# The relative bias copied from its SBUF table into the bias slot head by head, without the DRAM copy

### What does this kernel compute?

```python
def rel_pos_bias(n, w0, b0, g0, w1, b1, g1, w2, b2, dtype):
    pos = jnp.arange(-n + 1, n, dtype=dtype)[:, None]
    h = jax.nn.silu(ln(pos @ w0 + b0, g0))
    h = jax.nn.silu(ln(h @ w1 + b1, g1))
    h = h @ w2 + b2                      # (2n-1, 16)
    i = jnp.arange(n)
    idx = i[:, None] - i[None, :] + n - 1
    return jnp.transpose(h[idx], (2, 0, 1))   # (16, n, n), constant along diagonals
...
sim = einsum('bhid,bjd->bhij', q, k) * 8 + attn_bias   # a null column stands in front
sim = where(causal, -max, sim)
out = einsum('bhij,bjd->bhid', softmax(sim), v)
x = x + ln(out @ Wout, g_out)
```

### What does the change do?

The DRAM tensor, its semaphore and the two spreading transfers on ScalarE's queue are gone. SyncE's queue issues, at the two places where it loaded a slot, one transfer per head instead: from the one partition of `m_bias` that holds the head, 128 overlapping rows of 512 values, to the 128 partitions of the slot. VectorE's wait counts 16 transfers instead of one.

```diff
-        rel_bias = nc.dram_tensor("rel_bias", [2, HEADS, P, SEQ], F32, kind="Internal").ap()
...
             def relative_bias(l):
-                sp.wait_ge(rel_bias_out, 32)
-                sp.dma_start(bias[:, l], rel_bias[l].rearrange("h p c -> p h c")).then_inc(bias_in[l], 16)
+
+                sp.wait_ge(m_out_sb, 2)
+                for h in range(HEADS):
+                    skewed = bass.AP(m_bias, (2 * h + l) * (SEQ + P) + P - 1, [[2 * (SEQ + P), 1], [-1, P], [1, SEQ]])
+                    sp.dma_start(bias[:, l, h, :], skewed).then_inc(bias_in[l], 16)
...
-            def spread_relative(l):
-
-                skewed = bass.AP(m_bias, l * (SEQ + P) + P - 1, [[2 * (SEQ + P), HEADS], [-1, P], [1, SEQ]])
-                act.dma_start(rel_bias[l], skewed).then_inc(rel_bias_out, 16)
-
             for s in range(BEFORE_LOOP):
                 step(0, s)
-            act.wait_ge(m_out_sb, 2)
-            spread_relative(0)
             for layer in range(LAYERS - 1):
                 for s in range(BEFORE_LOOP, BEFORE_LOOP + STEPS):
                     step(layer, s)
-                    if (layer, s) == (0, 3):
-                        spread_relative(1)
...
-                        dve.wait_ge(bias_in[step.of_layer() - 1], 48)
+                        dve.wait_ge(bias_in[step.of_layer() - 1], 32 + 16 * HEADS)
```

More of the change, by code:

```diff
@@ L317, in build @@
             "warm_made", "down_in", "late_in", "m_shift_ready"))
-        attn_in, mask_in, rel_bias_out, out_done = (sem(n) for n in (
-            "attn_in", "mask_in", "rel_bias_out", "out_done"))
+        attn_in, mask_in, out_done = sem("attn_in"), sem("mask_in"), sem("out_done")
         bias_in = [sem("bias_in0"), sem("bias_in1")]
```

### Where does the old version spend its time?

One profiled execution on the slowest core, in us unless ns is written; L12 is line 12 of the kernel. 1 busy time (PEld: TensorE's weight loads), 2 busy tenths in 40 slices (PEclk: granted clock), 3 DMA queues, 4 the chain that ended last, 5 costly groups with the idle time before them and its releaser, 6 DMA issues.

```text
span 697.7 us, 13788 instructions
## 1 busy us (share of the span) xinstructions
PE 633.1 (91%) x4190; PEld 472.4 (68%) x4190; DVE 517.0 (74%) x1767; ACT 466.4 (67%) x1321; POOL 315.0 (45%) x372
## 2 busy tenths in 40 slices
PE   7987977988999999889899999999878989999996
PEld 3555645766776777667777777777655767777774
DVE  3664568866867767785887877877888888797763
ACT  1535544766777787675678678787667777868763
POOL 3223345334324244673664553544675575456200
PEclk8999967999999999986999999999999999999999
DMA  6900306987984100600000000000000000000000
GB/s 144 252 19 1 122 0 157 172 96 180 199 106 173 70 1 11 233 2 0 1 1 1 1 1 1 2 1 2 1 1 5 5 4 3 4 2 5 5 2 8
DMA packets 26920, 34.82 MB, mean 50 GB/s; under 512 B 4816, under 2 KB 15440, under 8 KB 26848
## 3 DMA queue, kind: packets, MB, share of 16 engines
q1 hardware_dynamic: 21424, 25.01, 11.2%
q10 hardware_dynamic: 5424, 8.93, 10.2%
HBM read 25.03 MB, written 8.91 MB: 49 GB/s over the span
## 4 chain that ended last, share of the span: by engine, by line
PE 65%; DVE 13%; issue 10%; ACT 9%; POOL 1%; SPq 1%; DMA 1%; DVEq 0%; POOLq 0%; ACTq 0%
PE bank L1200 51%; PE bank L1384 11%; ACT probs L681 3%; DVE probs L1014 2%; PE bank L1426 1%; ACT q_n L653 1%; DVE k_split L970 1%; ACT probs_t L695 1%; ACT o_t L672 1%; DVE o_t L1051 1%; DMA bias<-in_sw_up 1%; ACT q_stack L664 1%; DVE values L960 1%; DVE k_n L963 1%; DVE neg_max L1014 1%
## 5 line engine op out<-in xcount | busy, mean ns | idle before, releaser
L1014 DVE CUSTOM_DVE_ANT_0 probs<-bank,bias,neg_null 128x128 f32<-128x128 f32 (+3 forms) x384 | 202.4, 546 | 100.5 <-PE bank L1200 95.6
L681 ACT ACTIVATE probs<-probs,neg_max 128x128 f32<-128x128 f32 (+3 forms) x384 | 215.1, 563 | 84.5 <-DVE neg_max L1014 83.3
L1200 PE MATMUL bank<-keys,q_stack 128*128 128x128 f32 (+3 forms) x384 | 159.5, 426 | 10.8 <-issue 9.6
L695 ACT COPY probs_t<-bank 128x512 f32<-128x512 f32 (+2 forms) x216 | 110.7, 514 | 81.5 <-PE bank L1384 81.1
L1384 PE MATMUL bank<-ident,probs 128*128 128x128 f32 x960 | 155.9, 278 | 1.4 <-ACT probs_t L695 0.9
L1200 PE MATMUL bank<-probs_t,values 128*64 128x256 f32 x960 | 127.9, 396 | 13.2 <-DVE o_t L1051 9.0
L1384 PEld LDWEIGHTS bank<-ident,probs 128*128 128x128 f32 x960 | 118.2, 142 | 19.0 <-issue 1.7
L1200 PE MATMUL bank<-keys,q_ones 128*128 128x128 f32 (+3 forms) x384 | 123.3, 332 | 0.0
L1200 PEld LDWEIGHTS bank<-keys,q_stack 128*128 128x128 f32 x384 | 77.2, 201 | 40.2 <-issue 36.5
L1200 PEld LDWEIGHTS bank<-probs_t,values 128*64 128x64 f32 x960 | 61.9, 138 | 51.6 <-issue 22.7
L1200 PEld LDWEIGHTS bank<-keys,q_ones 128*128 128x128 f32 x384 | 77.1, 201 | 11.5 <-issue 11.5
(11 more groups left out here) (153 smaller groups left out, 900.8 us busy)
## 6 DMA issues: line engine op xcount, KB each, us to landing
rel_bias<-m_bias ACTq DMA_DIRECT2D x2, 4096.0 KB, 46.6
bias<-rel_bias SPq DMA_DIRECT2D x2, 4096.0 KB, 14.1
bias<-in_attn_bias SPq DMA_DIRECT2D x1, 4096.0 KB, 35.1
bias<-in_attn_bias SPq DMA_DIRECT2D x1, 3072.0 KB, 30.1
bias<-in_attn_bias SPq DMA_DIRECT2D x1, 2048.0 KB, 9.7
bias<-in_attn_bias SPq DMA_DIRECT2D x1, 1024.0 KB, 11.5
w_q<-in_w_q SPq DMA_DIRECT2D x1, 1024.0 KB, 5.5
x_res<-in_x SPq DMA_DIRECT2D x2, 256.0 KB, 6.7
```

Of the source, the lines that this page charges most:

```text
L681: act.activation(probs[:, i % RING, cols], probs[:, i % RING, cols], ACT.Exp, bias=neg_max[:, s % BATCH, h:h + 1], scale=-1.0, accum_out=s ...
L695: act.copy(probs_t[:, i % T_RING, 0:n * w], probs_t_bank[i % 2][:, 0:n * w]).then_inc(copied_scalar, 1)
L1014: dve.tensor_tensor_reduce(probs[:, i % RING, cols], scores_ps[i % 2][:, cols], part[:, h, :], -1.0, neg_null[:, s % BATCH, h:h + 1], ALU. ...
L1200: return pe.matmul(to, stationary, moving, start=start, stop=stop, skip_group_check=True)
```

### How long did it take before?

| | |
|---|---|
| time, median of 2 runs | 700.05 us (697.02 to 703.08) |
| profiled execution, own time | 699.52 us |
| its span | 697.7 us |
| PE busy | 633.1 us (91%) |
| VectorE busy | 517.0 us (74%) |
| ScalarE busy | 466.4 us (67%) |
| chain that ended last | PE 65%, DVE 13%, issue 10%, ACT 9%, DMA 1% |
| queue q1 (SyncE) | 21424 packets, 25.01 MB, 11.2% of 16 engines' span |
| queue q10 (ScalarE) | 5424 packets, 8.93 MB, 10.2% |
| HBM read, written | 25.03 MB, 8.91 MB |

### What was expected?

It took TensorE to bound the kernel around the change, with the loads hidden. Slot 0 full at 217.1 + 168 = 385 us, with VectorE still from 277, adds 108 us to 699: about 808 us, range 780 to 845.

### Did it help?

Run time went up by 12.9%.

The kernel takes 788.8 us (median of 11 runs, 785.42 to 795.02) against 699.25 us before (median of 10): the ratio is 1.129, with a 95% interval of 1.1245 to 1.1338. One more run of the new kernel, outside these 11, took 779.82 us. The ratios in this document leave out every run that was more than 1.5% above the fastest run of its kernel, so those of the experiments stand against the three fastest runs of the kernel before beside them (691.21 to 698.65 us) and not against the median given there. The profiled execution's span is 789.4 us against 697.7, so 91.7 us are to be explained.

A forecast was written before the change was run, and what follows sets the result against it.

The forecast's parts named there:

- Direction and mechanism: At the slot 0 load: single-partition reads with all engines make slot 0 late for layer 1; slower, chance 0.85.
- The room: Between slot 0 being free at 217.1 us and layer 1 wanting it at 276.7 us: 59.6 us.
- The mis-sized term: the rate: For the new transfers from the table into a slot: 25 GB/s, a quarter of 100 GB/s, so 168 us.
- Groups: At the source partitions of the table: they probably share their way out in groups, giving 25 GB/s.
- two bounds: For filling a slot: 42 us if the rate belongs to the DMA engines, 671 us if every partition has its own sixteenth.
- No second stall: At layer 2: slot 1 lands near 553 us, layer 2 starts near 595, so no wait unless a slot takes over 210.
- Taking the spreading copies away gives nothing: Beside layer 0's compute: the spreading copies run hidden there, and removing them gives back almost nothing.
- The strongest counter-case: At the slot load: 100 GB/s limits engines or DRAM writing, slot 42 us or less, time stays 699 us; within 2%: 0.13.

### Why was the prediction right, and which term was off?

- **Direction and mechanism: right.** It said that copying the relative bias straight from the table reads one SBUF partition with all DMA engines, that this is far slower than the load from DRAM, and that slot 0 would then be late for layer 1. Main cause: filling slot 0 took 144.6 us, from 218.2 to 362.8, where the load from DRAM took 14 us and only 59.6 us of room were there. Layer 1 began 85.8 us later than before. That is 94% of the 91.7 us between the two spans.
- **The source is the cause.** With the heads copied one by one as in the new kernel, but each reading 128 SBUF partitions of other data, the kernel took 703.7 us; with each reading the DRAM copy, 702.8; the kernel before beside them, 702.7.
- **The room: nearly right.** Slot 0 was free at 218.2 us, against 217.1 in the sum.
- **The mis-sized term: the rate.** It took a quarter of the 100 GB/s that 16 source partitions gave, 25 GB/s, hence 168 us a slot. Measured were 26.8 GB/s in the steady part and 29.0 over the slot (4.19 MB in 144.6 us), as transfers from one group of four partitions overlap those of the next. 168 - 144.6 is 23.4 us too much. The total was off by less, 808 against 788.8, as the sum also had the slot free 1.1 us early and left out the 5.9 us by which the rest of the kernel was slower.
- **Groups: right, then a guess.** That neighbouring partitions share a way out was an assumption between two bounds. The runs bore it out: copying the heads in the order 0, 4, 8, 12, 1 and so on, with nothing else changed, brought the kernel to 724.4 us and a slot from 144.6 to 86.2. The Trainium skill, "SBUF — State Buffer", section "Door 1: The DMA port swizzle", puts partitions 0 to 3 on one port at about 27.2 GB/s. The trace agrees, with 26.8; worked out from the page's figure the kernel takes an estimated 794 us, nearer than my 808.
- **No second stall: right.** I expected slot 1 to be full before layer 2 asks for it. Its last transfer was issued at 470.9 us, the DMA engines were idle from about 500 us on, and layer 2 first read it at 574.4. The only wait for a bias transfer is the one of 63.2 us.
- **Taking the spreading copies away gives nothing: right.** Without them, and with a fast source, the kernel was not faster than before (ratio 1.002 to 1.020).
- **Missed: what slow transfers do to other traffic.** The sum had VectorE waiting from 277 us. It waited from 299.6, since TensorE had stood still for 8.6 and 9.7 us, each time until about 2.4 us after an instruction packet had come, 20 and 39 us later than the same packet before. All of that hides behind the wait for the slot. With only four of the 16 heads taken from the table and the others from a wide source nothing waited for the bias, TensorE still stood for 8.6 us, and the kernel took 718.6 us; its profiled span was 8.9 us longer than with a wide source for all heads.
- **Open: 5.9 us from layer 1 on.** The sum had this part of the kernel unchanged; it took 426.6 us against 420.7. It began with a granted clock of 0.50, after some 60 us without matmuls, where it was 1.00 before, but the 3.0 us lost on the first 12 heads were nearly made good 20 heads later. With the heads copied in the other order it took 419.8 us. No run separates what is left.
- **The strongest counter-case** (the 100 GB/s belong to the engines or to writing DRAM, so a slot takes 42 us) did not happen: the same engines moved 283 to 318 GB/s from SBUF to SBUF once the source was wide.

### What carries over to other kernels?

Count the source partitions of a transfer as well as its destination's: a table that sits one row to a partition comes out at the rate of the few partitions read at once, however many DMA engines take part, and removing a DRAM copy can then turn a hidden 14 us into 145, of which 86 are waited for. Then set bytes over that narrow rate against the room between "buffer free" and "buffer needed", here 157 us at 26.8 GB/s against 60. If such a read can't be avoided, order it so that consecutive transfers read distant partitions (here 724.4 us instead of 788.8). Starting it earlier would need a free slot earlier; no run tried that.

### What did the runs show of the hardware?

- Transfers that each read one SBUF partition, neighbour after neighbour, run at 26.8 GB/s with the 16 engines 0.9 busy. DMA busy share alone says nothing of bandwidth: 0.91 went with 28 GB/s, 0.86 with 318.
- Consecutive transfers from partitions four apart run at 56 GB/s, those from neighbours at 26.8. In the first 8 us the former, too, had only 27.
- SyncE's issue of a transfer can itself last 9.8 us: of 256 KB transfers two were taken in 0.6 us each, the third in 6.9, and most further ones in 9.8. The 16 transfers for the second slot stood in line behind those for the first, up to 480.7 us.
- Slow transfers on one queue can stall an engine that has no data from them. TensorE stopped for 8.6 us and went on 2.3 us after an instruction packet that came at 247.8 us; before the change the same packet had come at 227.5. With the transfers at 56 GB/s it came at 237.5, and TensorE stopped for 1.5 us only and went on 2.4 us after it. That the late packet is what stopped it is read from the traces; that the slow transfers cause the stop is shown, as it was there with four of them and absent with none. The Trainium skill, "Runtime: NRT & Kernel Launch", section "Instruction fetch mechanics", says that instructions are fetched in blocks of 16 KiB over DMA and that this is mostly hidden. The block size agrees with this trace (35 packets, 0.57 MB); hidden it was not, beside these transfers.
